# Second pass of an edge convolution on Trainium2: one scan per head, ScalarE copies the carries, and loads are issued ahead of the wait for sums

## The diff under test

The scan is cut into two of 33 rows, one for each head, with a pair of PSUM banks and two semaphores of its own for each; TensorE refills a head's banks once that head's scan is done. ScalarE copies the carries after each scan, before it stages the sums, and the copy leaves VectorE. SyncE issues the load of chunk c + 4 once chunk c + 2 has been shifted, and ahead of the wait for the rows of chunk c.

```diff
@@ -202,6 +202,8 @@
         pB = banks[:, 6 * BANK:7 * BANK]
         pS = banks[:, 7 * BANK + 256:8 * BANK]
         FP = banks[:, 0:SW * J1]
+        HW = (CH + 1) * J1
+        FH = [banks[:, 2 * h * BANK:2 * h * BANK + HW] for h in range(H)]
         lifted = [banks[:, (4 + 2 * k) * BANK:(4 + 2 * k) * BANK + CH * J] for k in range(2)]
         FP4 = FP.rearrange("p (h c j) -> p h c j", h=H, j=J1)
         FP3 = FP.rearrange("p (c j) -> p c j", j=J1)
@@ -248,9 +250,11 @@
         squares_ready = sem("squares_ready")
         stat_ready, stat_summed = sem("stat_ready"), sem("stat_summed")
         var_ready, dev_ready = sem("var_ready"), sem("dev_ready")
-        bn_ready, bn_done, shifted, conv_u_free, conv_F, conv_X, conv_scaled, conv_lifted, conv_sum, starts_ready, search_done = (
-            sem(n) for n in ("bn_ready", "bn_done", "shifted", "conv_u_free", "conv_F", "conv_X", "conv_scaled", "conv_lifted", "conv_sum", "starts_ready",
+        bn_ready, bn_done, shifted, conv_u_free, carried, conv_X, conv_scaled, conv_lifted, conv_sum, starts_ready, search_done = (
+            sem(n) for n in ("bn_ready", "bn_done", "shifted", "conv_u_free", "carried", "conv_X", "conv_scaled", "conv_lifted", "conv_sum", "starts_ready",
                             "search_done"))
+        conv_F = [sem(f"conv_F{h}") for h in range(H)]
+        head_sum = [sem(f"head_sum{h}") for h in range(H)]
         rows_staged, sums_free = sem("rows_staged"), sem("sums_free")
         alpha_free = sem("alpha_free")
         exps_in, weights_ready, gat_sum = sem("exps_in"), sem("weights_ready"), sem("gat_sum")
@@ -384,22 +388,23 @@
 
             def conv_step(c, k, more):
                 if more:
-                    held(shifted, c + 2)
-                    load_msgs(c + 3, 1 - k)
+                    held(shifted, c + 3)
+                    load_msgs(c + 4, k)
                 store_sums(c, c * J, k)
 
             load_msgs(0, 0)
             sp.wait_ge(conv_ready, 1)
             load_msgs(1, 1)
-            held(shifted, 1)
-            load_msgs(2, 0)
+            for c in range(2):
+                held(shifted, c + 1)
+                load_msgs(c + 2, c)
             conv_step(0, 0, True)
             with sp.Fori(0, CHUNKS // 2 - 2) as it:
                 conv_step(2 * it + 1, 1, True)
                 sums_are_stored(0, it + 1)
                 conv_step(2 * it + 2, 0, True)
                 sums_are_stored(1, it + 1)
-            conv_step(CHUNKS - 4, 1, True)
+            conv_step(CHUNKS - 4, 1, False)
             sums_are_stored(0, CHUNKS // 2 - 1)
             conv_step(CHUNKS - 3, 0, False)
             sums_are_stored(1, CHUNKS // 2 - 1)
@@ -667,6 +672,8 @@
             def stage_sums(c, k):
                 act.wait_ge(conv_sum, c + 3)
                 act.sem_inc(act_turn, 1)
+                nc.scalar.copy(conv_x[1 - k].rearrange("p (c j) -> p c j", j=J1)[:, :, 0:1],
+                               conv_s[k].rearrange("p (c j) -> p c j", j=J1)[:, :, J:J1]).then_inc(carried, 1)
                 act.wait_ge(sums_free, c + 1)
                 nc.scalar.copy(conv_st[k][:, :, 0:SW],
                                conv_s[k].rearrange("p (c j) -> p j c", j=J1)[:, 1:J1, :]).then_inc(rows_staged, 1)
@@ -763,27 +770,24 @@
             nc.tensor.matmul(pS[:, 0:2 * C], ones[:, :], stat[:, :, :].rearrange("p a c -> p (a c)"),
                              start=True, stop=True).then_inc(stat_summed, 1)
 
-            def decay(c):
-
-                pe.wait_ge(conv_sum, c + 2)
+            def decay(c, h):
+
+                pe.wait_ge(head_sum[h], c + 1)
                 pe.sem_inc(pe_turn, 1)
                 here = keep_z[:, bass.ds(c, 1), :]
-                a = 0
-                while a < SW * J1:
-                    row, off = divmod(a, J1)
-                    room = min(BANK - a % BANK, SW * J1 - a)
-                    n = min(room, J1 - off) if off or room < J1 else room // J1 * J1
-                    if n >= J1:
-                        moving = here.to_broadcast([P, n // J1, J1])
-                    else:
-                        moving = here[:, :, off:off + n].rearrange("p a j -> p (a j)")
-                    last = nc.tensor.matmul(FP[:, a:a + n], ident_b[:, :], moving, start=True, stop=True)
-                    a += n
-                last.then_inc(conv_F, 1)
+                half = BANK // J1
+                nc.tensor.matmul(FH[h][:, 0:half * J1], ident_b[:, :], here.to_broadcast([P, half, J1]), start=True, stop=True)
+                nc.tensor.matmul(FH[h][:, half * J1:BANK], ident_b[:, :],
+                                 here[:, :, 0:BANK - half * J1].rearrange("p a j -> p (a j)"), start=True, stop=True)
+                nc.tensor.matmul(FH[h][:, BANK:(half + 1) * J1], ident_b[:, :],
+                                 here[:, :, BANK - half * J1:J1].rearrange("p a j -> p (a j)"), start=True, stop=True)
+                nc.tensor.matmul(FH[h][:, (half + 1) * J1:HW], ident_b[:, :],
+                                 here.to_broadcast([P, CH - half, J1]), start=True, stop=True).then_inc(conv_F[h], 1)
 
             pe.wait_ge(conv_ready, 1)
             with pe.Fori(0, CHUNKS) as c:
-                decay(c)
+                for h in range(H):
+                    decay(c, h)
 
             with pe.Fori(0, LAYERS) as L:
                 tails(L)
@@ -1010,31 +1014,38 @@
             v.memset(S2, 0.0)
             v.memset(stage2, 0.0)
             for buf in conv_x:
-                v.memset(buf.rearrange("p (h c j) -> p h c j", h=H, j=J1)[:, :, CH, :], 1.0)
+                v.memset(buf.rearrange("p (h c j) -> p h c j", h=H, j=J1)[:, :, CH, 1:J1], 1.0)
+                v.memset(buf.rearrange("p (c j) -> p c j", j=J1)[:, :, 0:1], 0.0)
             dve.drain().then_inc(conv_ready, 1)
             dve.sem_inc(conv_sum, 2)
             dve.sem_inc(conv_u_free, 2)
             dve.sem_inc(conv_X, 2)
+            dve.sem_inc(carried, 1)
+            for h in range(H):
+                dve.sem_inc(head_sum[h], 1)
 
 
             def conv_step(c, k):
-                xk, other = conv_x[k], conv_s[1 - k]
+                xk, sk = conv_x[k], conv_s[k]
                 x4 = xk.rearrange("p (h c j) -> p h c j", h=H, j=J1)
                 u3 = conv_u[k].rearrange("p (c j) -> p c j", j=J)
-                v.tensor_copy(xk.rearrange("p (c j) -> p c j", j=J1)[:, :, 0:1],
-                              other.rearrange("p (c j) -> p c j", j=J1)[:, :, J:J1])
                 dve.wait_ge(conv_lifted, c + 1)
                 v.scalar_tensor_tensor(x4[:, 1, 0:CH, 1:J1], u3[:, CH:C, :], SLOPE0,
                                        lifted[k].rearrange("p (c j) -> p c j", j=J), ALU.mult, ALU.max)\
                     .then_inc(conv_u_free, 1)
                 dve.drain()
+                dve.wait_ge(carried, c + 1)
+                dve.sem_inc(dve_turn, 1)
                 dve.wait_ge(conv_X, c + 3)
                 dve.sem_inc(dve_turn, 1)
                 dve.wait_ge(rows_staged, c + 1)
                 dve.sem_inc(dve_turn, 1)
-                dve.wait_ge(conv_F, c + 1)
-                v.tensor_tensor_scan(conv_s[k], FP, xk, 0.0, ALU.mult, ALU.add).then_inc(conv_sum, 1)
-                dve.drain()
+                dve.wait_ge(conv_F[0], c + 1)
+                v.tensor_tensor_scan(sk[:, 0:HW], FH[0], xk[:, 0:HW], 0.0, ALU.mult, ALU.add).then_inc(head_sum[0], 1)
+                dve.wait_ge(conv_F[1], c + 1)
+                v.tensor_tensor_scan(sk[:, HW:2 * HW], FH[1], xk[:, HW:2 * HW], 0.0, ALU.mult, ALU.add)\
+                    .then_inc(head_sum[1], 1)
+                dve.drain().then_inc(conv_sum, 1)
 
             with dve.Fori(0, CHUNKS // 2) as it:
                 for k in range(2):
```

## What the kernel has to compute

```python
h = concat([x[dst], x[src] - x[dst]], -1)
m = h @ W.T + b                              # 400000 x 64
m = (m - mean(m, 0)) * rsqrt(var(m, 0) + eps) * gamma + beta
m = where(m >= 0, m, 0.3 * m)
agg = segment_sum(m, dst)
cnt = segment_sum(ones, dst)
return agg / maximum(cnt, 1)[:, None]
```

## Baseline

| what | value |
|---|---|
| median of 3 runs | 17853.26 us |
| the profiled execution: its time, its span | 17884.25 us, 17882.5 us |
| second pass, scans from first to last start | 4296.3 to 5114.3 us |
| busy in 4400 to 4600 us: VectorE, ScalarE, GpSimd, TensorE | 178.49, 145.21, 142.13, 51.44 us |
| DMA in that stretch | share 0.70, 255 GB/s |
| mean of GpSimd's shift, of its leak | 2.89, 1.88 us |
| mean of ScalarE's ReLU, of its copy to PSUM, of its staging copy | 0.88, 0.83, 3.34 us |
| VectorE's carry copy of 66 elements in an attention layer (L1153, at 5997.86 us) | 0.39 us |
| one store, issued; one load, issued; the shift that waits for that load starts | 4680.62; 4681.46; 4687.00 us |

### Its profile

One profiled execution on the slowest core, in us unless ns is written; L12 is line 12 of the kernel. 1 busy time (PEld: TensorE's weight loads), 2 busy tenths in 40 slices (PEclk: granted clock), 3 DMA queues, 4 the chain that ended last, 5 costly groups with the idle time before them and its releaser, 6 DMA issues. The chain is left out here.

```text
span 17882.5 us, 50795 instructions
## 1 busy us (share of the span) xinstructions
PE 500.3 (3%) x2474; PEld 326.5 (2%) x2474; DVE 5783.0 (32%) x6778; ACT 3530.9 (20%) x3367; POOL 13328.3 (75%) x13656
## 2 busy tenths in 40 slices
PE   1000000001220000000001000000001000000000
PEld 1000000000110000000001000000001000000000
DVE  1433333335852222222221222222221222222223
ACT  0211111113741111111111111111111111111111
POOL 6777777777777777777777777777777777777776
DMA  7333333334732222222221222222221222222222
GB/s 300 89 82 80 79 81 81 79 79 150 256 128 51 56 58 56 56 56 58 56 53 41 56 56 56 58 56 56 58 56 36 56 58 56 56 58 56 56 56 51
DMA packets 598129, 1347.98 MB, mean 75 GB/s; under 512 B 238801, under 2 KB 259218, under 8 KB 597474
## 3 DMA queue, kind: packets, MB, share of 16 engines
q0 software_dynamic: 428640, 459.97, 16.1%
q1 hardware_dynamic: 169472, 887.87, 13.1%
HBM read 679.96 MB, written 666.95 MB: 75 GB/s over the span
## 5 line engine op out<-in xcount | busy, mean ns | idle before, releaser
L447 POOL DMA_INDIRECT rows<-table,ring_ids x12500 | 11829.2, 946 | 3831.1 <-issue 3810.5
L1146 DVE TENSOR_TENSOR logit<-rows,alpha_e 128x50 f32<-128x50 f32 x375 | 93.8, 250 | 6692.3 <-DMA rows<-table,ring_ids 6692.3
L688 ACT ACTIVATE banks<-exps 128x825 f32<-128x825 f32 x750 | 618.1, 857 | 7154.6 <-DVE exps L1164 7154.6
L1171 DVE TENSOR_TENSOR_SCAN S<-banks,X 128x1716 f32<-128x1716 f32 x375 | 1399.3, 3731 | 28.4
L1167 DVE TENSOR_TENSOR X<-rows,banks 128x1600 f32<-128x1600 f32 x375 | 1120.0, 2987 | 755.4 <-ACT X L691 755.4
L696 ACT COPY stage_rows<-S 128x1650 f32<-128x1650 f32 x375 | 1233.0, 3288 | 0.0
L968 DVE TENSOR_TENSOR z<-rows,banks 128x1600 f32<-128x1600 f32 x125 | 373.1, 2985 | 1228.0 <-DMA rows<-table,ring_ids 1225.3
L654 ACT ACTIVATE z<-z 128x1600 f32<-128x1600 f32 x125 | 192.1, 1537 | 2118.7 <-DVE z L968 2118.7
L695 ACT COPY stage_rows<-run_max 128x50 f32<-128x50 f32 x375 | 88.8, 237 | 2628.3 <-DVE S L1171 2628.3
L960 DVE COPY X<-banks 128x64 f32<-128x64 f32 x125 | 34.8, 278 | 1438.4 <-ACT X L650 1438.4
L447 POOL DMA_INDIRECT node_rows<-sums,end_ring x392 | 389.8, 994 | 127.2 <-issue 119.7
(11 more groups left out here) (223 smaller groups left out, 4061.4 us busy)
## 6 DMA issues: line engine op xcount, KB each, us to landing
sums<-stage_rows SPq DMA_DIRECT2D x438, 850.0 KB, 3.5
rows<-table,ring_ids POOLq DMA_INDIRECT x12500, 2.5
conv_dst<-z SPq DMA_DIRECT2D x25, 4000.0 KB, 26.4
ein<-conv_dst SPq DMA_DIRECT2D x125, 800.0 KB, 4.3
msgs<-z SPq DMA_DIRECT2D x125, 800.0 KB, 3.6
sums<-rows SPq DMA_DIRECT2D x62, 850.0 KB, 3.9
ein<-msgs SPq DMA_DIRECT2D x63, 800.0 KB, 5.1
rows<-msgs SPq DMA_DIRECT2D x62, 800.0 KB, 5.4
```

Source lines behind the costliest of these rows:

```text
L447: return pool.indirect_dma_start(out=out_, out_offset=None, in_=table_, in_offset=at(col))
L688: nc.scalar.activation(FP4[:, h, :, 1:J1], exps[:, 0, h, None, :].to_broadcast([P, CH + 1, J]), ACT.Exp)
L1171: v.tensor_tensor_scan(S[:, :], FP, X[:, :], 0.0, ALU.mult, ALU.add).then_inc(gat_sum, 1)
```

## Expected

Three close rings were to bound the second pass: VectorE 5.4 us, ScalarE 5.5, about 10.9 for two steps; with 0.15 of slips, 5.6 a step. That is 1.0 less over 124 steps, -124 us: 17,730 us, range 17,697 to 17,785.

## Timing with the edit

New time over old: 0.9932, so faster.

The changed kernel takes 17731.74 us (median of 6 runs, 17731.12 to 17732.18), the kernel before 17851.86 us in the same session. The ratio is 0.9932, with a 95% interval of 0.9923 to 0.9942: 120.1 us less.

The account below looks back on a forecast made before the run.

Parts of the forecast that it names:

- not about 4: SyncE's loads in the second pass: issued when the shift two steps earlier has ended, claimed about 4 us sooner.
- within a step VectorE is the ring: Convolution's second pass before: carry copy waits out GpSimd's leak, then lifted half 0.98, drain 0.38, scan 3.73 us; step 6.60.
- a second ring as long: Second pass before: the load issued at 4688.06, behind the store, lets GpSimd shift only at 4693.45.
- Removing the copy from VectorE: Second pass: without the carry copy, VectorE's lifted half overlaps GpSimd's leak instead of following it; VectorE needs 5.4 us.
- TensorE drops out by the split: Second pass: TensorE refills one head's banks during the other head's scan, so it no longer bounds the step.
- slips: Second pass: 0.15 us a step added because three rings are this close, giving 5.6 us a step.
- the term for VectorE's gaps: VectorE's step: drain of 0.38 us plus about 0.3 for a second scan's start and the waits, within 5.4 us.
- the one for ScalarE: ScalarE's step: staging copy 3.34, two lifts 1.7, carry about 0.25, waits 0.2; 5.5 us.
- The third ring: Second pass: scan, staging, lift and scan two steps later form a ring of about 10.9 us for two steps.
- The way to the other side: Second pass: earlier loads delay stores, staging waits for a buffer; 6.9 us a step, +37 us, 17,890; slower by over 0.2%: 0.03.

## Looking back

### Why the prediction was right, and where a step of it missed

The forecast was 17,730 us and 5.6 us a step; measured were 17731.74 us and 5.61 us, 120.1 us less than before, where 124 was forecast. The total was right, to an extent by luck; the picture behind it was right in part.

**The main cause.** The gain comes chiefly from the earlier loads. In a step GpSimd adds the shift to the loaded messages and then makes one half of the leaky ReLU (the leak) for the chunk before, VectorE scans, ScalarE stages the sums as rows. Before, SyncE issued the load for a later chunk behind the store of an earlier one, which waits for the staging, which waits for the scan, which waits for GpSimd, which waits for a load: one ring (a chain of waits that comes back to its start) of 20.2 us for three steps in the timeline, 6.7 us a step, where the mean step was 6.60 us. With nothing changed but SyncE's order the kernel went from 17843.4 to 17748.2 us, 95.2 us less and 5.79 us a step. With everything changed but SyncE's order it gained 21.5 us. After the change a load still stands behind a store (store issued at 4689.62, load at 4690.73), but behind one of a chunk earlier, so four steps share the ring: by an estimate from the 20.2 us of before, 5.1 us a step, which is below the 5.61 us measured. The load issued at 4684.70 is used by the shift at 4692.66, 7.96 us later, where it was 5.39 us before (4688.06 to 4693.45): 2.6 us sooner and not about 4, but enough, as such a load lands after 5.4 us, and GpSimd waited for no load between 4400 and 4900 us. In the kernel before, loads of half the size took 36.2 us off, which shows the load's time as a link of that ring.

**The step that missed: "within a step VectorE is the ring", with the load as a second ring as long.** The forecast took the copy of the carries on VectorE, 1.29 us where 0.39 us was seen elsewhere, as waiting out GpSimd's leak. It did wait, but the leak was late because the load was: with the early loads alone the copy's median fell from 1.20 and 1.44 us to 0.36 and 0.68 us while it stayed where it was. So the kernel before ran by one long ring, through the load; the shorter one through VectorE's copy and GpSimd's leak takes 5.79 us a step by itself, and not 6.6. An expectation on that reading was off too: with the carry copy put back on VectorE and the rest of the change kept, the kernel was to take 17811 us and took 17750.2 us, since GpSimd's shift starts 0.09 us after VectorE's lifted half and not 0.5 us.

**Removing the copy from VectorE: right, but small and not alone.** With early loads and the copy on VectorE, the lifted half (VectorE's half of the leaky ReLU), the shift, the leak and the end of the copy form a ring of 5.78 us, with two scans as with one. In the one with two scans the leak ended at 4687.50 us and the copy at 4687.58 us. With the copy gone the lifted half runs beside the leak. With everything changed but SyncE's order the scan started 0.25 us after the leak's end and not 1.35 us as before, 1.1 us less in a ring of three steps; 0.24 us a step was measured. The Trainium skill, page "SBUF — State Buffer", section "SBUF: two separate sides", describes a shared port pair that a VectorE copy in a two-port mode and a GpSimd operation hold exclusively, so that the second waits out the first; the copy's ends 0.07 to 0.10 us behind the leak's agree. By the same page's section "Who interferes with whom" ScalarE never waits for it: ScalarE's carry copies took 0.32 to 0.33 us in the timeline, also beside a running leak, which agrees. That this port is the cause, and not another link between the two engines, no run here isolated.

**TensorE drops out by the split: right.** With the scan in one piece again the kernel took 17745.0 us, and VectorE waited for TensorE's banks in every step looked at, 0.6 to 0.9 us. With carries on ScalarE and the split both, the step goes from 5.78 to 5.61 us, some 21 us; either one alone on top of the early loads bought at most 0.02 us a step.

**The size of the rings after.** VectorE was put at 5.4 us, ScalarE at 5.5, GpSimd at 4.8, with 0.15 us of slips on the longest. ScalarE's busy time is 5.05 us a step, although a carry copy took it 0.32 us and not 0.25, since its operations overlap; it waits for VectorE. GpSimd's busy time is 4.77 us. VectorE alone fills the step: about 4.76 us of operations and 0.85 us of gaps (0.50, and 0.21 or 0.49) are 5.61 us. So the term for VectorE's gaps was mis-sized (0.38 + 0.3 for them and a second start), the one for ScalarE was too large, and the slips, added without a row for them, made up for both: that part of the hit was luck. The third ring, scan, staging, lift and scan two steps later, was put at 10.9 us; in the timeline about 0.7 of its 11.2 us for two steps is a gap between the end of ScalarE's lift (its copy to PSUM) and the start of VectorE's lifted half, so it needs some 10.5 us and does not set the step. That VectorE's gaps are the limit now is read from the trace; no run took one away.

**The way to the other side did not come.** The feared case was that earlier loads delay the stores until staging waits for a free buffer. Store and load share the queue and the rate rose from 255 to 301 GB/s, yet the landings stayed at 3.7 to 3.9 us for stores and 5.0 to 5.4 us for loads, and ScalarE waited for no buffer.

### What to carry to other kernels

Where one queue issues loads and stores in program order, look whether a load stands behind a wait for a store's data: such a load can close a ring through several engines over several steps, and no engine's busy time shows it. Issuing it one chunk further ahead does not open the ring but spreads it over one step more. An operation that lasts longer than its size asks for may be the sign of another link being late; before it is moved, find what made the thing it waits for late. When several rings are nearly as long, try each part of a change alone and left out: here one part brought 95 us alone, and on top of it the two others brought some 21 us together and next to nothing one by one.

### What the runs showed that was not expected

In the kernel before, halving the load from 800 to 400 KB, issued about 1 us after a store of 850 KB on the same queue, took only 1.2 us off 5.1 and 5.4 us to landing. If the other half of the bytes costs as much, some 2.7 to 3.0 us of the landing do not depend on the load's size; that is an estimate from these two sizes, and it includes whatever the store costs the load. The Trainium skill, page "DMA: Bandwidth & Descriptors", section "Anatomy of one DMA — SWDGE (gpsimd) path", splits the time of a DMA issued by GpSimd into a fixed part and one that grows with the bytes. The landings of these SyncE loads are in keeping with such a split, but two sizes do not test it.

Cutting the scan of 1716 elements (3.73 us) into two of 858 cost next to nothing on VectorE: 1.94 and 1.92 us, of which 0.08 us overlap in the timeline, so 3.78 us from start to end.
